# Expert weights loaded per tile from HBM into a ring of six buffers, in a routed feed-forward kernel

**Profile.** One profiled execution on the slowest core, in us unless ns is written; L12 is line 12 of the kernel. 1 busy time (PEld: TensorE's weight loads), 2 busy tenths in 40 slices (PEclk: granted clock), 3 DMA queues, 4 the chain that ended last, 5 costly groups with the idle time before them and its releaser, 6 DMA issues.

```text
span 174.1 us, 4562 instructions
## 1 busy us (share of the span) xinstructions
PE 136.6 (78%) x1082; PEld 125.9 (72%) x1082; DVE 112.0 (64%) x532; ACT 107.6 (62%) x366; POOL 102.5 (59%) x133
## 2 busy tenths in 40 slices
PE   0278999990799869721969999999999999999700
PEld 0166798980699859510359999999999999999600
DVE  1589688950967974577437739849579497595200
ACT  2177469890569441130059889888898888888300
POOL 7588864238788788877300643646737547277620
PEclk9999999997599995555699999999999999999975
DMA  3999999901111111111033231313213122100000
GB/s 85 320 406 414 432 440 429 288 8 63 35 49 47 47 46 36 63 33 63 32 79 69 79 79 50 93 46 80 87 39 90 57 62 75 43 30 30 24 0 0
DMA packets 11965, 19.36 MB, mean 111 GB/s; under 512 B 2209, under 2 KB 8868, under 8 KB 11312
## 3 DMA queue, kind: packets, MB, share of 16 engines
q1 hardware_dynamic: 9680, 14.92, 25.0%
q0 software_dynamic: 2272, 4.30, 7.0%
HBM read 14.36 MB, written 5.30 MB: 113 GB/s over the span
## 4 chain that ended last, share of the span: by engine, by line
PE 54%; issue 13%; POOL 11%; DVE 7%; DMA 5%; ACT 3%; SPq 1%; POOLq 0%; ACTq 0%
PE bank L1023 20%; PE bank L1012 20%; POOL table L379 9%; DMA xs<-in_x 3%; PE bank L897 3%; PE bank L1002 2%; PE bank L931 2%; PE bank L912 2%; PE bank L870 2%; PE bank L886 2%; POOL rows L368 2%; DMA table<-rows,slot 1%; DVE wms L599 1%; DMA hx<-table 1%; PE bank L921 1%
## 5 line engine op out<-in xcount | busy, mean ns | idle before, releaser
L414 POOL DMA_INDIRECT out<-ob,oidx x39 | 41.8, 1071 | 40.4 <-DVE ob L836 29.8
L523 ACT ACTIVATE act<-bank,w1s 128x128 f32<-128x128 f32 x156 | 44.5, 369 | 9.6 <-PE bank L1012 8.3
L1023 PE MATMUL bank<-w2s,act 128*128 128x128 f32 x312 | 41.4, 276 | 0.6 <-ACT act L523 0.6
L1012 PE MATMUL bank<-htt,w1s 128*128 128x128 f32 x312 | 41.2, 275 | 0.0
L379 POOL DMA_INDIRECT table<-rows,slot x32 | 31.8, 995 | 14.2 <-issue 13.9
L1023 PEld LDWEIGHTS bank<-w2s,act 128*128 128x128 f32 x312 | 38.0, 192 | 0.9 <-ACT act L523 0.9
L1012 PEld LDWEIGHTS bank<-htt,w1s 128*128 128x128 f32 x312 | 37.9, 192 | 0.0
L507 ACT ACTIVATE hln<-hx 128x128 f32<-128x128 f32 x39 | 19.8, 507 | 11.4 <-DMA hx<-table 11.4
L821 DVE COPY w1s<-w 128x516 f32 x39 | 18.0, 462 | 6.5 <-ACT act L523 3.6
L809 DVE COPY gp<-hx 128x2 f32<-128x2 f32 x39 | 6.3, 163 | 15.3 <-issue 14.1
L825 DVE COPY w2s<-w 128x512 f32 x39 | 16.2, 415 | 0.0
(11 more groups left out here) (113 smaller groups left out, 216.2 us busy)
## 6 DMA issues: line engine op xcount, KB each, us to landing
hx<-table SPq DMA_DIRECT2D x39, 67.0 KB
w<-in_w SPq DMA_DIRECT2D x1, 2064.0 KB, 18.7
w<-in_w SPq DMA_DIRECT2D x1, 2048.0 KB, 22.2
xs<-in_x SPq DMA_DIRECT2D x1, 1024.0 KB, 7.0
ct<-in_ctx_t SPq DMA_DIRECT2D x1, 1024.0 KB, 12.3
cn<-in_ctx_n SPq DMA_DIRECT2D x1, 1024.0 KB, 14.3
out<-ob,oidx POOLq DMA_INDIRECT x39, 2.2
table<-zrow SPq DMA_DIRECT2D x1, 536.0 KB, 25.9
```

The lines of the kernel that those rows point to most:

```text
L414: nc.gpsimd.indirect_dma_start(out=out, out_offset=bass.IndirectOffsetOnAxis(ap=oidx[u][:, 0:1].bitcast(U32), axis=0), in_=ob[u][:, :], in ...
L523: last = nc.scalar.activation(act[u][:, cs], up_ps[u][:, cs], ACT.Gelu, bias=w1s[u][:, F + c:F + c + 1])
L1012: last = nc.tensor.matmul(up_ps[u][:, cs], w1s[u][:, cs], htt[u][:, :], start=True, stop=True)
L1023: last = nc.tensor.matmul(dn_ps[u][:, 0:D], act[u][:, cs], w2s[s % STEP][:, cs], start=(c == 0), stop=(c == FC - 1))
```

**Old kernel.**

- time, median of 3 (lowest, highest): 175.33 us (174.69, 176.45)
- span of the profiled execution: 174.1 us
- TensorE matmul busy: 136.6 us, 78%
- VectorE busy: 112.0 us, 64%
- ScalarE busy: 107.6 us, 62%
- GpSimd busy: 102.5 us, 59%
- moved by DMA: 19.36 MB, mean 111 GB/s

**Task.**

```python
x = x + tanh(g_xattn) * (softmax(mask(layernorm(x) @ ctx.T / sqrt(128))) @ ctx @ W_merge.T + b_merge)
h = layernorm(x)
probs = softmax(h @ Wr)                      # 8 experts
e, p_max = argmax(probs), max(probs)
y = gelu(h @ W1[e] + b1[e]) @ W2[e] + b2[e]  # 128 -> 512 -> 128
x = x + tanh(g_ffn) * p_max * y
```

**Modification.** The two weight arrays and the first bias become one array `w_12` in HBM, one contiguous row of 1028 floats for each expert and partition. The resident copies and `stage_weights` go. SyncE loads the weights of each tile's expert (526 KB) into a ring `ws` of six; the ring of token tiles grows from six to eight, that of output tiles from three to six. The norm of a tile moves from ScalarE to VectorE, the small copy `gp` goes, and all loops over tiles are written out.

```diff
-        w1 = sb("w1", [P, E, F + FC])
-        w2 = sb("w2", [P, E, F])
...
+        hx = [sb(f"hx{u}", [P, PW]) for u in range(NH)]      # NH = 8
+        ws = [sb(f"ws{u}", [P, WIDE]) for u in range(NW)]    # NW = 6, WIDE = F + FC + F
-        w1s = [sb(f"w1s{u}", [P, F + FC]) for u in range(UN)]
-        w2s = [sb(f"w2s{u}", [P, F]) for u in range(STEP)]
+        oidx = [sb(f"oidx{u}", [P, 1], I32) for u in range(NO)]   # NO = 6
+        ob = [sb(f"ob{u}", [P, D]) for u in range(NO)]
...
# SyncE
-            sp.dma_start(w1[:, :, :], w_1).then_inc(w_in, 16)
-            sp.dma_start(w2[:, :, :], w_2).then_inc(w_in, 16)
+            def load_weights(s):
+                if s >= NW:
+                    sp.wait_ge(dn_done, s - NW + 1)
+                e = sp.value_load(e_i[0:1, s // ROW, s % ROW:s % ROW + 1], min_val=0, max_val=E - 1)
+                sp.dma_start(ws[s % NW][:, :], w_12[bass.ds(e, 1), :, :].rearrange("o p f -> (o p) f")
+                             ).then_inc(ws_in[s % NW], 16)
+            def load_tokens(s):
+                if s >= NH:
+                    sp.wait_ge(tile_done, s - NH + 1)
+                start = sp.value_load(st_i[0:1, s:s + 1], min_val=0, max_val=E * REGION - P)
+                sp.dma_start(hx[s % NH][:, :], table[bass.ds(start, P), :]).then_inc(tile_in[s % NH], 16)
             sp.wait_ge(tables, 1)
-            starts = [start_of(s) for s in range(UN)]
+            for s in range(3):
+                load_weights(s)
             sp.wait_ge(zero_out, 16)
             sp.wait_ge(row_out, 16 * B)
-            for s in range(FIRST):
-                load(s, None, starts[s] if s < UN else start_of(s))
-            with sp.Fori(0, LOOPS) as i:
-                for s in range(FIRST, FIRST + STEP):
-                    load(s, i, start_of(s, i))
+            for s in range(3):
+                load_tokens(s)
+            for s in range(3, TILES):
+                load_weights(s)
+                load_tokens(s)
...
# ScalarE
-                nc.scalar.activation(hln[s % UN][:, :], h[:, 0:D], ACT.Identity, bias=h[:, C_SHIFT:C_SHIFT + 1],
-                                     scale=h[:, C_RSTD:C_RSTD + 1]).then_inc(normed_t, 1)
+            for s in range(TILES + 1):
+                if s < TILES:
+                    turn_copy(s)
+                if s >= 1:
+                    gelu(s - 1)
...
# VectorE
+            def norm_tile(s):
+                dve.wait_ge(tile_in[s % NH], 16 * (s // NH) + 16)
+                if s >= UN:
+                    dve.wait_ge(t_turned, s - UN + 1)
+                h = hx[s % NH]
+                nc.vector.tensor_scalar(hln[s % UN][:, :], h[:, 0:D], h[:, C_RSTD:C_RSTD + 1],
+                                        h[:, C_SHIFT:C_SHIFT + 1], ALU.mult, ALU.add).then_inc(normed_t, 1)
...
-                nc.vector.tensor_copy(w1s[s % UN][:, :],
-                                      w1[:, bass.ds(e, 1), :].rearrange("p o f -> p (o f)")).then_inc(w1_staged, 1)
...
-                nc.vector.tensor_copy(w2s[v][:, :],
-                                      w2[:, bass.ds(e, 1), :].rearrange("p o f -> p (o f)")).then_inc(w2_staged, 1)
...
+            norm_tile(0)
+            norm_tile(1)
+            for s in range(TILES + 4):
+                if s + 2 < TILES:
+                    norm_tile(s + 2)
+                if s < TILES:
+                    if s % ROW == 0:
+                        load_experts(s // ROW)
+                    stage(s)
                 if s >= 4:
                     finish(s - 4)
...
# TensorE
-                pe.wait_ge(w1_staged, tile(s, i) + 1)
+                pe.wait_ge(ws_in[s % NW], 16 * (s // NW) + 16)
...
-                    last = nc.tensor.matmul(up_ps[u][:, cs], w1s[u][:, cs], htt[u][:, :], start=True, stop=True)
+                    last = nc.tensor.matmul(up_ps[u][:, cs], ws[s % NW][:, cs], htt[u][:, :], start=True, stop=True)
...
-                    last = nc.tensor.matmul(dn_ps[u][:, 0:D], act[u][:, cs], w2s[s % STEP][:, cs], start=(c == 0),
+                    last = nc.tensor.matmul(dn_ps[u][:, 0:D], act[u][:, cs],
+                                            ws[s % NW][:, F + FC + P * c:F + FC + P * c + P], start=(c == 0),
                                             stop=(c == FC - 1))
```

More of the change, by code:

```diff
@@ L32 @@
 UN = 3
[L33 to L39, removed]
+ROW = 6
+ROWS = -(-TILES // ROW)
+SLOTS = ROWS * ROW
 EROW = 8
+NW = 6
+NH = 8
+NO = 6
+WIDE = F + FC + F
 REGION = TOKENS + P
@@ L62, with build @@
 U8 = mybir.dt.uint8
-def build(nc, x, ctx_n, ctx_t, mask, gates_b, wm_wr, w_1, w_2, b_2, out):
+def build(nc, x, ctx_n, ctx_t, mask, gates_b, wm_wr, w_12, b_2, out):
     with ExitStack() as stack:
@@ L100, in build @@
         half = sb("half", [P, G])
-        t_f = sb("t_f", [P, ROWS * STEP])
+        t_f = sb("t_f", [P, SLOTS])
         p_f = sb("p_f", [P, 1])
@@ L150, in build @@
         dcnt = sb("dcnt", [P, E - 1])
[L151 to L162, removed]
+        past = sb("past", [P, SLOTS, E - 1])
+        tmp_a = sb("tmp_a", [P, SLOTS, E - 1])
+        tmp_b = sb("tmp_b", [P, SLOTS, E - 1])
+        ef = sb("ef", [P, SLOTS])
+        prior = sb("prior", [P, SLOTS])
+        nsel = sb("nsel", [P, SLOTS])
+        nsel2 = sb("nsel2", [P, SLOTS])
+        k1 = sb("k1", [P, SLOTS])
+        k128 = sb("k128", [P, SLOTS])
+        stf = sb("stf", [P, SLOTS])
+        thr = sb("thr", [P, SLOTS])
+        skip = sb("skip", [P, SLOTS])
         e_i = sb("e_i", [P, ROWS, EROW], I32)
[L164 to L168, removed]
+        st_i = sb("st_i", [P, SLOTS], I32)
+        hx = [sb(f"hx{u}", [P, PW]) for u in range(NH)]
+        ws = [sb(f"ws{u}", [P, WIDE]) for u in range(NW)]
+        xz = [sb(f"xz{u}", [P, D]) for u in range(ROW)]
         hln = [sb(f"hln{u}", [P, D]) for u in range(UN)]
         htt = [sb(f"htt{u}", [P, P]) for u in range(UN)]
-        w1s = [sb(f"w1s{u}", [P, F + FC]) for u in range(UN)]
-        w2s = [sb(f"w2s{u}", [P, F]) for u in range(STEP)]
         act = [sb(f"act{u}", [P, F]) for u in range(UN)]
-        oidx = [sb(f"oidx{u}", [P, 1], I32) for u in range(UN)]
-        ob = [sb(f"ob{u}", [P, D]) for u in range(UN)]
+        oidx = [sb(f"oidx{u}", [P, 1], I32) for u in range(NO)]
+        ob = [sb(f"ob{u}", [P, D]) for u in range(NO)]
         bank = [pb(f"bank{i}") for i in range(8)]
@@ L193, in build @@
         small_in = sem("small_in")
-        w_in = sem("w_in")
+        b2_in = sem("b2_in")
+        ws_in = [sem(f"ws_in{u}") for u in range(NW)]
         zero_out = sem("zero_out")
@@ L244, in build @@
         tables = sem("tables")
-        tile_in = [sem(f"tile_in{u}") for u in range(STEP)]
+        staged = sem("staged")
+        tile_in = [sem(f"tile_in{u}") for u in range(NH)]
         normed_t = sem("normed_t")
-        w1_staged = sem("w1_staged")
-        w2_staged = sem("w2_staged")
-        staged = sem("staged")
         t_turned = sem("t_turned")
@@ L255, in build @@
         tile_done = sem("tile_done")
-        store_begun = sem("store_begun")
-        tile_out = [sem(f"tile_out{u}") for u in range(UN)]
+        tile_out = [sem(f"tile_out{u}") for u in range(NO)]
         def load_of(g):
             return next(i for i, (a, b) in enumerate(LOADS) if a <= g < b)
[L263 to L268, removed]
         block = stack.enter_context(nc.Block())
@@ L286, in _ @@
                 load_in(what, i)
-            sp.dma_start(w1[:, :, :], w_1).then_inc(w_in, 16)
-            sp.dma_start(w2[:, :, :], w_2).then_inc(w_in, 16)
-            sp.dma_start(b2[:, :, :], b_2.partition_broadcast(P)).then_inc(w_in, 16)
+            sp.dma_start(b2[:, :, :], b_2.partition_broadcast(P)).then_inc(b2_in, 16)
             sp.wait_ge(consts, 1)
@@ L345, in _ @@
             count_up(rows[:, :, C_TOK], [[S, B]], 0, 1)
-            count_up(t_f[:, :], [[1, ROWS * STEP]], -LEAD, 0)
+            count_up(t_f[:, :], [[1, SLOTS]], 0, 0)
             count_up(p_f[:, :], [[1, 1]], 0, 1)
@@ L417, in store @@
                     bounds_check=last_token, oob_is_err=False).then_inc(tile_out[u], 16)
[L420 to L428, removed]
+            for s in range(TILES):
+                pool.wait_ge(tile_done, s + 1)
+                store(s, s % NO)
+            for u in range(NO):
+                pool.wait_ge(tile_out[u], 16 * len(range(u, TILES, NO)))
         @block.scalar
@@ L498, in _, with turn_copy, gelu @@
             nc.scalar.activation(warm[:, :], tg[:, 0:1], ACT.Gelu)
-            def norm_tile(s, i=None):
-                sc.wait_ge(tile_in[s % STEP], lap(s, i, STEP) * 16 + 16)
+            def turn_copy(s):
+                sc.wait_ge(t_turned, s + 1)
                 if s >= UN:
-                    sc.wait_ge(t_turned, tile(s, i) - (UN - 1))
-                h = hx[s % STEP]
-                nc.scalar.activation(hln[s % UN][:, :], h[:, 0:D], ACT.Identity, bias=h[:, C_SHIFT:C_SHIFT + 1],
-                                     scale=h[:, C_RSTD:C_RSTD + 1]).then_inc(normed_t, 1)
```

(120 more changed lines are left out.)

**Forecast.** The prediction took TensorE to bound the kernel from 89.2 us on, at 1.87 us a tile. Its sum: 175.3 - 0.2 (faster first norm) + 0.8 (start delay) + 0.4 (small later stalls) = 176.3 us, range 173.8 to 183.0.

**After the run.** The kernel now needs 24.4% more time.

| | before | after |
|---|---|---|
| time, median (runs) | 175.12 us (4) | 218.58 us (4), 216.35 to 220.08 |
| ratio, 95% interval | | 1.2438 (1.234 to 1.2535) |
| time of the profiled execution | | 219.5 us |
| its span | 174.1 us | 217.3 us |
| moved by DMA | 19.36 MB | 35.80 MB |

The kernel became 43.5 us slower. The last row gives the place: the tile stage takes 117.1 us in place of 75.1, 3.00 us a tile in place of 1.92. Its start is 0.7 us later, and what lies behind the last matmul is 0.4 us longer (10.1 against 9.7 us).

What follows compares the result with a forecast made beforehand.

Steps and rivals of the forecast that it cites:

- within 1%: Whole kernel: time within 1% of the one before, chance 0.48; faster by over 1% 0.12, slower by over 1% 0.40.
- What bounds the stage: Tile stage: TensorE bounds it, 1.87 us a tile, 72.9 us for 39, and the change leaves every matmul record in place.
- The ring of six gives each load some five tiles, 9 us, so single late transfers are absorbed: Weight loads in the tile stage: the ring of six gives each some five tiles, 9 us, absorbing single late transfers.
- the issuing engine: SyncE's issuing of loads in the tile stage: the prediction's sum has no term for it.
- Written-out loops: VectorE in the tile stage: writing out loops saves gaps that TensorE didn't wait for, so no gain there.
- DMA volume: Tile stage: weights add 281 GB/s to the present 68 GB/s; DMA share about 0.95, it just fits.
- DMA falling behind: Tile stage: mixed packets reach only 320 of 353 GB/s, 2.06 us a tile, about 183 us; slower by over 1% 0.40.
- The fill: Start of the tile stage: 0.8 us of delay, less about 0.2 us from a faster norm of the first tile.
- 0.8 us of delay: Start of the tile stage: three weight loads run while the last scatters land and token loads wait, 0.8 us.
- the faster norm: Norm of the first tile, in the fill: the only possible gain, about 0.2 us.

**Why the prediction was wrong.**

The prediction gave 176.3 us with a range of 173.8 to 183.0 and most of the chance to "within 1%"; measured were 218.58 us.

**The main cause.** The changed kernel couples three engines in a closed loop, and SyncE, which feeds it, has no time to spare: a stall that reaches SyncE is never made up. SyncE may load tokens into a ring buffer only after `finish` of an old tile (the last VectorE work of a tile, which frees its token buffer and its output bank); VectorE does `finish` only behind a norm that waits for new tokens; TensorE's second product waits for the finished tile, and the weight loads, issued ahead of the token loads, wait for that product. Longer rings alone (twelve weight buffers for six, sixteen token buffers for eight, no load less) brought the time from 218.58 to 196.81 us, half of the loss. SyncE's issuing is the second limit, hidden behind the first: each load costs it 1.10 us, 0.76 of it for reading a register, so two loads a tile are 2.2 us against TensorE's 1.87. With the long rings and weight loads of a fixed expert, without that register read, 182.49 us were left, 14.3 us less again. The fixed expert with the short rings had given nothing (218.67 us). From the first token issue to the last the changed kernel takes 107.9 us: 83.2 us of SyncE's own pace and 24.7 us in which it waits for `finish` and the second product. In four variants that kept both register reads the waits were 16.8, 12.8, 11.5 and 1.3 us (thin weight loads, no register reads on VectorE, `finish` ahead of the norm, longer rings), and the rest stayed 82.7 to 83.6 us. By these numbers an estimate of the loss is 24.7 us of waits and 12.5 us of pace (38 times 2.2 less 1.87); some 6 of the 43.5 us aren't placed.

**What bounds the stage: right for before, wrong for after.** The prediction took TensorE's 1.87 us a tile and left it in place, since no matmul was removed. TensorE's matmuls were the same; it waited for what they needed. Between 100 and 160 us the changed kernel did 108 to 117 records in 20 us, where it had done 182.

**"The ring of six gives each load some five tiles, 9 us, so single late transfers are absorbed": the step that failed.** It counted weight buffers and looked at the weights' use, and for that alone it holds: no engine waited for a weight load. The token ring wasn't counted, nor the order of work on SyncE and VectorE. From the end of tile s-6, which frees the buffer, to the end of tile s-4, which needs the new tokens to have been normed, there are two tiles, not five. A round of 0.76 us (register), 2.9 us (issue to landing) and 0.94 us (VectorE) makes an estimate of 2.3 us a tile, where TensorE needs 1.87. It isn't the whole: with VectorE's register reads it comes to 2.75 us, and 3.00 us were measured; with thin weight loads it comes to 2.2 us, and 2.81 were measured. The kernel before had no such loop: its token buffer, in a ring of six, was free after `stage`, four steps ahead of `finish`, because a copy of 0.16 us had saved the gate and the token number, and its norm ran on ScalarE, beside the order of VectorE. Both were removed as savings; this is read from the code, and no run put either back. With only the order on VectorE changed, `finish` ahead of the norm, the time was 203.92 us, 14.7 us less.

**Missing from the sum: the issuing engine.** The prediction priced the new loads in bytes and gave SyncE no time. SyncE paid a register read and an issue for each tile before the change too; neither is in any busy share, so the share rows of the profile don't show that a second pair has no room. The timeline of the kernel before did: its first eight token loads took 6.99 us to issue, 0.87 us each, three of them with the register read done beforehand. This term, put at nothing, was the second step that failed; without one of the two register reads a tile, 14.3 us came back once the rings were long.

**Written-out loops "save gaps of VectorE that TensorE didn't wait for": right before, wrong after.** The largest gaps are VectorE's reads of six expert numbers into registers, about 2.7 us once in six tiles, and they were still there. Ahead of `finish` and behind the wait for tokens they were on the loop: without them the time was 205.20 us, 13.4 us less.

**DMA volume: the step held, nearly to its limit.** The prediction wanted 353 GB/s at a share of about 0.95 (its own terms, 281 and 68 GB/s, add up to 349). With longer rings and the fixed expert, which cut both limits, the kernel moved 374 to 388 GB/s at a share of 1.0 and TensorE ran without a gap from 120 to 160 us. The rival that it named, DMA falling behind, gave 183 us and is not what happened: thin weight loads of 16 KB in place of 526 KB left 209.33 us (one run). The weights do lengthen the loop through latency: a token load lands in 1.8 us beside the thin loads and in 2.9 us beside the full ones. The Trainium skill (SBUF — State Buffer, "The DMA setup-cost knee") gives a transfer about 2 us plus its bytes at 436 GB/s. An estimate from that page for the token load is 2.2 us, and for the weight load 3.2 us; measured were 2.9 and 3.9 us in the changed kernel, so both loads are slower than that beside each other. Beside the thin loads the token load took 1.8 us, less than the page's figure, so the 2 us are not a floor here.

**The fill: right in the number, by luck.** The prediction took 0.8 us of delay less 0.2 us for the faster norm; the first product started at 90.11 us, not 89.38, 0.7 us later. Two misses cancel in it. The three early weight loads held the token loads back by more: with thin weight loads, and the last scatter started at the same time (80.8 us), the first token load was issued at 84.21 us, not 86.46, 2.3 us earlier. And the last scatter had started 2.7 us earlier than in the kernel before (80.83 against 83.51 us), a gain of the first stage that the prediction didn't have.

**A smaller part is the clock.** The granted clock was 1.00 between 86 and 160 us before, and 0.83 to 1.00 between 100 and 200 us after, by window of 20 us. After TensorE's stalls of 4.33, 2.93 and 3.29 us the eight matmuls of a product took 1.84 to 2.05 us, at the 1.2 GHz level, not 1.06 us at 2.4 GHz; after stalls of 3.03 and 2.81 us they took 1.13 us. TensorE's busy time for the matmuls of the tile stage grew from 93.3 to 105.2 us, and these 11.9 us are the most that the clock can account for; part of them fell into time in which it would have waited. The kernel with long rings and the fixed expert had no gaps from 120 to 160 us and a granted clock of 1.00 there.

**What stays open.** The two rings were lengthened together, so the shares of the token ring and the weight ring aren't known. The parts overlap: the cuts of 21.8, 14.7 and 13.4 us were made one at a time and can't be added. Of the last 7.2 us (182.49 against 175.27 for the kernel before, timed beside it) the traces show 5.5: a start of the tile stage 1.3 us later and 4.2 us more inside it, most between 90 and 110 us, where TensorE waited; the DMA share was 0.98 from 100 to 110 us, so DMA may be part of it. No run took that apart. Written-out loops and the norm on VectorE are in that kernel too, so they can't be behind most of the loss.

**What to carry to other kernels.**

Before moving a load into a loop, write down for each ring the round from "buffer freed" to "buffer needed again", with every engine's program order in it, and divide its time by the tiles it spans; what counts is the round with the most time a tile, and whether the engine that feeds it has time left to make up a stall. Give the issuing engine a row of its own in the sum: the distance of two issues that wait for nothing, taken from the timeline of its queue, times the loads per tile. And a test that removes one limit and shows nothing doesn't clear it where two limits lie close together: taking SyncE's register read from the weight loads was worth 0 us with short rings and 14.3 us with long ones.

**What the runs showed of the hardware.**

- A load whose address comes from a register read out of SBUF costs SyncE 1.10 us, 0.34 us of it the issue; six register reads in a row cost VectorE about 2.7 us. Neither is counted as busy.
- In the kernel with long rings and the fixed expert, a weight load issued right behind a token load took 0.43 us to issue and at times more, up to 1.28 us; one issued after a wait took 0.34. At a DMA share of 1.0 token loads of 67 KB landed in 4.9 us in the median, not 1.8 as beside the thin loads. The Trainium skill (DMA: Bandwidth & Descriptors, "Where 436 GB/s comes from") gives 435 GB/s for the SBUF side and about 358 GB/s for the HBM side of a core, and says that the HBM side binds loads from HBM. All traffic together reached 374 to 388 GB/s here in windows of 20 us, with 4.1 KB and 0.5 KB pieces mixed, and 440 GB/s in one slice of the input stage of the kernel before, so here the lower figure didn't bind.
- Short pieces are dear: with the thin weight loads 48 GB/s took a DMA share of 0.21, 2.3 GB/s for each hundredth; with the full ones 388 GB/s took 1.03, 3.8 for each.
- The landing of one stream depends on the other: three weight loads of 526 KB, issued while the last scatters were under way, put off the first token load by 2.3 us against the same kernel with thin loads.
